# Adding the experts' rows in DRAM: scatters that add into three parts in turn

**Profiler page.** The page is one execution under the profiler, slowest core; times in us unless marked ns, Lnnn a source line. Parts: engine busy times, 40 slices in busy tenths (PEclk is TensorE's granted clock), DMA queues, the critical chain, the costliest instruction groups (busy, mean ns, idle before and its releaser), DMA issues.

```text
span 748.5 us, 19824 instructions
## 1 busy us (share of the span) xinstructions
PE 681.6 (91%) x4772; PEld 513.6 (69%) x4773; DVE 494.9 (66%) x2297; ACT 447.8 (60%) x1140; POOL 389.9 (52%) x468
## 2 busy tenths in 40 slices
PE   6699999999999999993859999999999999979990
PEld 6357777777777777762437888888888788835550
DVE  1578888888888888862345565666656566537784
ACT  1268888888888888862205666766676666610100
POOL 3001555556555555554533565656565556547666
PEclk9699999999999999996889999999999999989996
DMA  9996222222222222232375554555555455349984
GB/s 289 312 295 210 77 75 74 74 74 75 76 76 75 76 74 74 74 116 82 110 219 158 153 157 147 161 156 158 162 156 159 141 163 158 97 175 316 325 278 141
DMA packets 73834, 111.61 MB, mean 149 GB/s; under 512 B 11447, under 2 KB 56380, under 8 KB 73793
## 3 DMA queue, kind: packets, MB, share of 16 engines
q1 hardware_dynamic: 57088, 72.15, 32.1%
q0 software_dynamic: 14592, 36.87, 13.6%
q10 hardware_dynamic: 2112, 2.10, 0.9%
HBM read 63.47 MB, written 51.78 MB: 154 GB/s over the span
## 4 chain that ended last, share of the span: by engine, by line
PE 82%; DMA 5%; issue 4%; DVE 2%; SPq 2%; POOL 2%; ACT 1%; POOLq 0%; DVEq 0%; ACTq 0%
PE ps L785 18%; PE ps L807 9%; PE ps L716 8%; PE ps L657 6%; PE ps L626 4%; PE ps L800 4%; PE ps L640 4%; PE ps L721 4%; PE ps L620 4%; PE ps L700 3%; PE ps L676 2%; PE ps L667 2%; PE ps L794 2%; PE ps L634 2%; PE ps L684 2%
## 5 line engine op out<-in xcount | busy, mean ns | idle before, releaser
L551 POOL DMA_INDIRECT pair_rows<-work,dest x160 | 157.6, 985 | 120.8 <-issue 94.7
L785 PE MATMUL ps<-w,work 128*128 x640 | 165.9, 382 | 0.8 <-ACT work L929 0.3
L528 POOL DMA_INDIRECT slots<-row,slot_i x128 | 126.0, 984 | 62.9 <-issue 54.7
L785 PEld LDWEIGHTS ps<-w,work 128*128 128x128 f32 x640 | 121.7, 191 | 19.2 <-issue 2.9
L807 PE MATMUL ps<-w2e,work 128*128 x320 | 96.0, 382 | 0.7 <-DVE work L1227 0.5
L1227 DVE COPY work<-ps 128x128 f32<-128x128 f32 x160 | 46.8, 293 | 74.8 <-PE ps L794 73.1
L936 ACT ACTIVATE work<-ps,wt 128x256 f32<-128x256 f32 x160 | 75.9, 474 | 14.6 <-PE ps L807 2.4
L926 ACT ACTIVATE work<-ps 128x128 f32<-128x128 f32 x160 | 44.4, 278 | 63.7 <-PE ps L785 63.7
L929 ACT COPY work<-ps 128x256 f32<-128x256 f32 x160 | 59.6, 373 | 25.0 <-PE ps L800 17.1
L832 ACT ACTIVATE work<-ps 128x1024 f32<-128x1024 f32 x64 | 65.5, 1023 | 11.0 <-PE ps L626 10.8
L800 PE MATMUL ps<-ident,work 128*128 128x128 f32 x320 | 61.9, 276 | 8.2 <-DMA work<-slots 8.2
(11 more groups left out here) (178 smaller groups left out, 1405.6 us busy)
## 6 DMA issues: line engine op xcount, KB each, us to landing
work<-slots SPq DMA_DIRECT2D x160, 136.0 KB
w<-pair_rows SPq DMA_DIRECT2D x32, 512.0 KB, 4.7
w2e<-in_L_ffn_W_dram SPq DMA_DIRECT2D x1, 4096.0 KB, 22.4
h2T_dram<-work SPq DMA_DIRECT2D x32, 128.0 KB, 1.7
out_dram<-w SPq DMA_DIRECT2D x32, 128.0 KB, 3.6
x_all<-in_L_attn_x_dram SPq DMA_DIRECT2D x3, 1280.0 KB, 12.9
pair_rows<-work,dest POOLq DMA_INDIRECT x160
slots<-no_row SPq DMA_DIRECT2D x17, 136.0 KB, 3.2
```

Source lines behind the costliest of these rows:

```text
L528: gp.indirect_dma_start(slots, bass.IndirectOffsetOnAxis(ap=slot_i[:, t5.p, k:k + 1], axis=0), row[:, t5.p, :], None).then_inc(scattered[t ...
L551: gp.indirect_dma_start(pair_rows, bass.IndirectOffsetOnAxis(ap=dest[:, q, :], axis=0), yb[:, q % 4, :], None, bounds_check=N * TOPK - 1, ...
L785: mm = pe.matmul(ps[:, 2 + q % 2, 0:2 * HE], xbT[:, q, j, :], w13[:, ds(e, 1), j, :].rearrange("p o n -> p (o n)"), start=(j == 0), stop=( ...
```

**Timings so far.**

| what | value |
|---|---|
| median of 3 runs | 750.81 us (749.87 to 751.68) |
| profiled execution: its time, its span | 750.16 us, 748.5 us |
| TensorE busy | 681.6 us, 91% |
| VectorE, ScalarE, GpSimd busy | 494.9, 447.8, 389.9 us |
| modulation rows on TensorE (L597), on the chain that ended last | from 12.33 us, 4.18 us |
| VectorE's wait after them, then the two products with the gate rows (L970, L972) | from 16.54 us, 1.22 us each |
| VectorE: `q_max` of the first tile (L1106) | starts at 29.09 us |
| span 392 to 655 us (experts): TensorE busy, DMA share | 260.63 of 263 us, 0.50 |
| span 675 to 700 us (rest of the shared expert): TensorE busy, DMA share | 25.00 of 25 us, 0.96 |
| one scatter of a block on GpSimd (L551) | 985 ns, 160 times |
| HBM read, written | 63.47 MB, 51.78 MB |

**Computes.**

```python
mod = (_silu(c) @ wmod).reshape(2, 6, 1, -1)
sa, ca, ga, sb, cb, gb = (mod[:, i] for i in range(6))      # ga, gb kept at least 0.25 from zero
h = layernorm(x) * (1 + ca) + sa
x = x + ga * attention(h)
xf = (layernorm(x) * (1 + cb) + sb).reshape(4096, 256)
weights, indices = top_k(softmax(xf @ Wg), 4)
for e in range(32):
    tok, w = tokens of expert e, their weights
    y = y.at[tok].add(swiglu(xf[tok], W1[e], W2[e], W3[e]) * w)
x = x + gb * (y + swiglu(xf, Ws1, Ws2, Ws3))
```

**Change tried.** Instead of one row for each token and choice, the experts' results are added into `sums`, three parts of 4096 rows. Block b adds to part b mod 3, and its scatter waits until that of block b - 3 has finished. The parts are set to zero during the attention. In the end three rows of each token are loaded, by three transfers. Besides, the 32 clears are shared by three queues (8 GpSimd, 12 ScalarE, 12 SyncE, before 16 GpSimd and 16 SyncE), the table's steps come ahead of VectorE's products of the shared expert, one product of the shared expert goes ahead of the attention's last step, and the products for the modulation rows and what VectorE does with them go behind the first tile's `q`.

```diff
-        pair_rows = dram("pair_rows", [N * TOPK, D])
+        sums = dram("sums", [SUMS * N, D])                 # SUMS = 3
 ...
         def keep(ta, t0, t1, t2, t3, t4, t5):              # SyncE, each tile
+            sp.dma_start(sums[ds(SUMS * P * t4.n, SUMS * P), :].rearrange("(k p) d -> p k d", p=P),
+                         no_row[:, 0:D].unsqueeze(1).to_broadcast([P, SUMS, D])).then_inc(s["sums_in"], 16)
 ...
-            with sp.Fori(TAILS // 4, E // 4) as i:         # TAILS = 16
+            with sp.Fori((POOL_TAILS + ACT_TAILS) // 4, E // 4) as i:    # 8, 12
                 clear_tails(sp, Table(sp, tail_i, E * REGION - P), Count(sp, i, 4, 0, {}), s["nobody_in"])
 ...
             def load_pairs(n, t):
-                ge(sp, s["y_half_d"], n - 3)
-                sp.dma_start(pr[:, t, :, :].rearrange("p k d -> p (k d)"), pairs_of[ds(P * n, P), :]).then_inc(pr_in[t], 16)
+                ge(sp, s["y_sum_d"], n - 3)
+                for k in range(SUMS):
+                    sp.dma_start(pr[:, t, k, :], sums[ds(P * n + k * N, P), :]).then_inc(pr_in[t], 16)
 ...
             def scatter(b0, b1, b2, b3, b4, r):            # GpSimd
                 q = (r - 4) % SLOTS
-                ge_all(gp, (s["yb_d"], b4 + 1), (s["dest_d"], b4 + 1))
-                gp.indirect_dma_start(pair_rows, bass.IndirectOffsetOnAxis(ap=dest[:, q, :], axis=0), yb[:, q % 4, :], None,
-                                      bounds_check=N * TOPK - 1, oob_is_err=False).then_inc(yb_sent[q % 4], 16)
+                before = (q - SUMS) % 4
+                ge_all(gp, (s["yb_d"], b4 + 1), (s["dest_d"], b4 + 1), (yb_sent[before], 4 * (b4 - SUMS - before) + 16))
+                gp.indirect_dma_start(sums, bass.IndirectOffsetOnAxis(ap=dest[:, q, :], axis=0), yb[:, q % 4, :], None,
+                                      bounds_check=SUMS * N - 1, oob_is_err=False, compute_op=ALU.add).then_inc(yb_sent[q % 4], 16)
+            gp.wait_ge(s["sums_in"], 16 * NT)
 ...
-            for b in range(B):                             # TensorE: from ahead of the tiles ...
-                modulation_rows(b)
 ...
+                    if isinstance(t0.n, int) and t0.n == 0:    # ... to behind the first tile's q
+                        all_modulation_rows()
 ...
             shared_gate(0, 0)                              # ScalarE, after the attention
+            act.wait_ge(s["tail_i_d"], 1)
+            clear_four(POOL_TAILS, POOL_TAILS + 4)
             shared_gate(0, 1)
+            clear_four(POOL_TAILS + 4, POOL_TAILS + ACT_TAILS)
 ...
-            shared_act(0, [0])                             # VectorE, after the attention
+            blocks_of_experts()
+            shared_act(0, [0])
+            experts_of_blocks()
+            rows_of_blocks()
             shared_act(0, [1])
-            blocks_of_experts()
             shared_out(0)
             shared_act(1, [0])
-            experts_of_blocks()
-            rows_of_blocks()
+            table_out()
             shared_act(1, [1])
-            table_out()
 ...
-                    dve.scalar_tensor_tensor(out=is_e[:, :], in0=xb[:, r, EXPERT:EXPERT + TOPK], scalar=eb,
-                                             in1=choice_no[:, :], op0=ALU.is_equal, op1=ALU.mult,
-                                             accum_out=nth_choice[:, r % 2, :]).then_inc(s["nthc_d"], 1)
 ...
-                    dve.tensor_tensor(y_half[:, t % 2, :, :], pr[:, t, 0:2, :], pr[:, t, 2:4, :], ALU.add).then_inc(s["y_half_d"], 1)
+                    dve.tensor_tensor(y_half[:, t % 2, :], pr[:, t, 0, :], pr[:, t, 1, :], ALU.add).then_inc(s["y_half_d"], 1)
```

More of the change, by code:

```diff
@@ L45 @@
 NOWHERE = 1 << 20
+SUMS = 3
 WHOLE = float(1 << 23)
@@ L219, in adaln_kernel @@
         region_of = sb("region_of", [P, E])
-        choice_no = sb("choice_no", [P, TOPK])
         block_no = sb("block_no", [P, 2])
@@ L280, in adaln_kernel @@
         act_bT = view(4, P); yb = view(4, D)
-        is_e = sb("is_e", [P, TOPK]); is_e_w = sb("is_e_w", [P, TOPK]); nth_choice = sb("nth_choice", [P, 2, 1])
+        is_e_w = sb("is_e_w", [P, TOPK])
         wt = sb("wt", [P, SLOTS, 1]); dest = sb("dest", [P, SLOTS, 1], I32)
@@ L291, in weights_view @@
             return next_part(w13_area, w13_end, dims)
-        pr = weights_view(4, TOPK, D); y_half = weights_view(2, 2, D); y_sum = weights_view(4, D); y_gated = weights_view(2, D)
+        pr = weights_view(4, SUMS, D); y_half = weights_view(2, D); y_sum = weights_view(4, D); y_gated = weights_view(2, D)
         out_t = weights_view(4, D)
@@ L298, in adaln_kernel @@
         flat = ps[:, :, :].rearrange("p b n -> p (b n)")
-        names = """c_in wmod_first_in wmod_in w_in wo_in wg_in shared_in experts_in tails_in nobody_in const_a const_done
+        names = """c_in wmod_first_in wmod_in w_in wo_in wg_in shared_in experts_in tails_in act_tails_in nobody_in const_a const_done sums_in
             tanh_done silu_twice silu_done wide_done modcol_mm modcol_done row_mods_mm gate_steps modrow_done
@@ L311, in adaln_kernel @@
             g_mm u_mm gate_s_d act_s_d z_mm ws2_gated_d x2_d
-            xbT_mm xbT_d up_mm gate_d actb_d actT_mm actT_d down_mm yb_d wt_d nthc_d dest_d
+            xbT_mm xbT_d up_mm gate_d actb_d actT_mm actT_d down_mm yb_d wt_d dest_d
             y_half_d y_sum_d y_gated_d out_d""".split()
         s = {n: sem(n) for n in names}
+        array_at = sb("array_at", [P, NB // SUMS + 1, SUMS])
         x_in = [sem(f"x_in{i}") for i in range(4)]
@@ L326, in adaln_kernel @@
         out_rows = out.rearrange("b s d -> (b s) d")
-        pairs_of = pair_rows.rearrange("(t k) d -> t (k d)", k=TOPK)
         x_parts = (0, 2, 12, 22, NT)
         GROUPS = NT // 4
-        TAILS = E // 2
+        POOL_TAILS, ACT_TAILS = 8, 12
         EARLY = 2
@@ L436, in _ @@
                 sp.wait_ge(scattered[p], 16 * TOPK * NT // 2)
-            sp.wait_ge(s["tails_in"], 16 * TAILS)
-            sp.wait_ge(s["nobody_in"], 16 * (1 + E - TAILS))
+            sp.wait_ge(s["tails_in"], 16 * POOL_TAILS)
+            sp.wait_ge(s["act_tails_in"], 16 * ACT_TAILS)
+            sp.wait_ge(s["nobody_in"], 16 * (1 + E - POOL_TAILS - ACT_TAILS))
             sp.wait_ge(s["table_d"], 3)
@@ L493, in _ @@
             gp.iota(region_of[:, :], [[REGION, E]], base=0, channel_multiplier=0, allow_small_or_imprecise_dtypes=True)
-            gp.iota(choice_no[:, :], [[1, TOPK]], base=0, channel_multiplier=0, allow_small_or_imprecise_dtypes=True)
+            gp.iota(array_at[:, :, :], [[0, NB // SUMS + 1], [N, SUMS]], base=0, channel_multiplier=0, allow_small_or_imprecise_dtypes=True)
             gp.iota(block_no[:, :], [[P, 2]], base=0, channel_multiplier=1, allow_small_or_imprecise_dtypes=True)
@@ L497, in _ @@
             for p in range(2):
-                gp.iota(row[:, p, META:META + 1], [[0, 1]], base=(p - 2) * TOPK * P, channel_multiplier=TOPK,
+                gp.iota(row[:, p, META:META + 1], [[0, 1]], base=(p - 2) * P, channel_multiplier=1,
                         allow_small_or_imprecise_dtypes=True)
@@ L542, in _ @@
             gp.wait_ge(s["tail_i_d"], 1)
-            with gp.Fori(0, TAILS // 4) as i:
+            with gp.Fori(0, POOL_TAILS // 4) as i:
                 clear_tails(gp, Table(gp, tail_i, E * REGION - P), Count(gp, i, 4, 0, {}), s["tails_in"])
@@ L599, in modulation_rows, with all_modulation_rows @@
                     mm.then_inc(s["row_mods_mm"], 1)
-            pe.wait_ge(s["wmod_in"], 16)
-            pe.wait_ge(s["wide_done"], 1)
-            for b in range(B):
-                modulation_rows(b)
-            pe.wait_ge(s["wT_done"], 1)
[L605 to L611, removed]
+            def all_modulation_rows():
+                pe.wait_ge(s["wmod_in"], 16)
+                pe.wait_ge(s["wide_done"], 1)
+                for b in range(B):
+                    modulation_rows(b)
+                for i in range(2):
+                    for o in range(KD):
+                        for j in range(KD):
+                            at = (3 + i) * D + P * o
+                            mm = pe.matmul(ps[:, S_BANK, 4 * i + 2 * o:4 * i + 2 * o + 2], wmod_sb[:, j, at:at + P], c_silu[:, j, :],
+                                           start=(j == 0), stop=(j == KD - 1))
+                mm.then_inc(s["modcol2_mm"], 1)
+            pe.wait_ge(s["wT_done"], 1)
             def scores(t1):
                 if isinstance(t1.n, int) and t1.n == 0:
-                    pe.wait_ge(s["wo_done"], 1)
+                    pe.wait_ge(s["sums_clear"], 1)
                     pe.wait_ge(s["wg_in"], 16)
@@ L649, in to_rank, with shared_up @@
                 return mm
-            def shared_up(g, p, turn, hc, part=early):
+            def shared_up(g, p, turn, hc, part=early, products=range(2)):
                 rows = part[0]
@@ L654, in shared_up @@
                 ge(pe, s["act_s_d"], 2 * g + (hc - 1))
-                for m, wsb, done in ((0, ws1_sb, "g_mm"), (2, ws3_sb, "u_mm")):
```

(41 more changed lines are left out.)

**Forecast.** The prediction took the clears' chain to bound the transition and TensorE to set the pace in experts and sums. Transition -6, experts 0, sums -3 and zeroing +1 made -8 us: 750.8 becomes 743 us, range 736 to 772 us.

**After the run.** Change in run time: +5.2%.

The changed kernel takes 788.79 us (median of 3 runs, 788.35 to 790.19) against 750.81 us: 1.0518 times as long, 95% interval 1.0494 to 1.0543. Its profiled span is 786.7 us, before 748.5 us.

What follows compares the result with a forecast made beforehand.

Steps and rivals of the forecast that it cites:

- the term of the experts' stretch: Experts: TensorE sets the pace at 1.62 us a block, the adding scatter just fits within three blocks; put at 0.
- 4.1 to 4.6 us: Experts: estimated adding scatter from start to landing, 3.1 us plain plus 1 to 1.5 us, against 4.87 us available.
- The way named to the other side: Experts: adding scatter exceeds 4.87 us; at 5.5 us, 1.83 us a block, about 776 us; chance of slower 0.37.
- The transition: From the counts to the last clear landed: earlier and fewer SyncE clears take 6 us off, not 7.
- dropping four of SyncE's sixteen clears: Transition: with 12 clears instead of 16, SyncE's share, 14 us for 16, ends 3.5 us sooner.
- The zeroing: Attention: 12.6 MB of zeros delay the last scatters to `slots` by about 1 us.
- moving the modulation products: Start: the products leave it, but VectorE's gate products then wait for them ahead of the first `q_max`; put at 0.
- The sums: End of the kernel: fewer bytes and a shorter first addition save about 1.5 us at either end, 3 us.
- the 8 us of the forecast: Whole kernel: the net gain, -6 - 3 + 1 = -8 us, from 750.8 to 743 us.

**Why the prediction was wrong.**

The prediction was 743 us, in a range of 736 to 772 us, with faster as the likeliest; measured were 788.79 us. Direction and range both missed.

**The main cause: adding makes the scatter a longer instruction on GpSimd, and GpSimd became the engine that sets the pace of the experts.** A plain scatter of 128 rows occupies GpSimd for 0.98 us, an adding one for 1.56 us, and at least 0.30 us pass before the next. That is 1.28 us and 1.86 us for each block, against 1.62 us that TensorE needs. From the first of the 160 scatters to the last it took 301.1 us instead of 261.3 us, 39.8 us more; the usual spacing, 1.86 instead of 1.62 us, makes 38 us of that over the 159 intervals. The whole stretch of the experts grew by 39.3 us. With the adding alone taken out of the changed kernel, it took 745.77 us instead of 788.79 us; with the adding (and the zeroing that it needs) alone put into the kernel before, that took 797.81 us instead of 750.3 us. In both the pace went with the adding: 1.62 us without, 1.86 us with it.

**The step that failed** is the term of the experts' stretch, which was put at 0. The prediction took the adding as 1 to 1.5 us more from start to landing, worked out that 4.1 to 4.6 us fit into the three blocks, 4.87 us, that a scatter has until it is waited for, and stopped there. Three transfers can be in flight at once, but their instructions run on GpSimd one after another: the budget for what GpSimd does is one block, 1.62 us. In the profile before, 0.98 us of busy time and 0.30 us of pause left 0.34 us of it, and the adding took 0.58 us. Two readings would have shown how narrow that was: the mean time of one scatter against the spacing of TensorE's products, and the 0.30 us pause between scatters that wait for nothing. What an adding scatter would take there no row of before could tell.

The landing came out near the forecast by luck. The last scatter of the kernel before landed 2.12 us after its start, the last of the changed kernel 2.69 us after its start; each is 1.13 us after its instruction's end. For these last scatters, then, all of the 0.57 us that adding costs lies in GpSimd's own time. The 1 to 1.5 us of the prediction came from no row, and it set them on GpSimd's 0.98 us plus 2.12 us, though the 2.12 us already hold the 0.98 us. In the whole stream, with adding alone put into the kernel before, a scatter landed 4.0 us after its issue at the median and 6.4 us at most:

```profile
DMA to landing us min/median/max: 2.7/4.0/6.4
```

So the 4.1 to 4.6 us were about right for the usual scatter, out of two terms that were not, and they were checked against the budget that did not bind.

**The way named to the other side had the right stretch and nearly the right pace, and the wrong mechanism.** It let the wait for the scatter three blocks back set 1.83 us a block, for 776 us. With four parts and four in flight the scatters stayed 1.86 us apart and the kernel took 789.2 us, so the wait isn't what sets the pace; from the first scatter to the last it took some 2 us less (298.7 instead of 301.1 us), which a larger zeroing took back. Nor is it the bytes: with half of them in the adding scatters, the DMA share of the stretch fell from 0.82 to 0.61 and the scatters stayed 1.86 us apart (782.03 us).

**In these runs GpSimd's time went with the packets and not with the bytes.** With adding, its queue moved 35.77 MB in 29,568 packets; with plain scatters, 35.75 MB in 14,208. With half the bytes to add, 27.38 MB, there were again 29,568 packets, and the instruction again took 1.56 us. The Trainium skill, "DMA: Bandwidth & Descriptors", section "SWDGE vs HWDGE vs iDMA", says that the descriptors of a transfer issued from GpSimd are computed in software on that engine. This case's trace agrees so far: 1.56 us with all and with half the bytes, and 1.67 us for the first scatter, which found no earlier one in flight. That the additional packets are what takes the 0.58 us was argued from these counts and not tried by itself.

**The other terms**, by the profiles:

- The transition was to give 6 us and gave 3.9 us. Counted from ScalarE's last row, SyncE's first clear went out after 9.3 us instead of 13.1 us, 3.8 us where 3.5 us were forecast. But dropping four of SyncE's sixteen clears was to save 3.5 us more, and it saved 1.2 us: twelve took 12.8 us where sixteen had taken 14.0 us. With ScalarE's twelve issued beside them the median clear occupied either queue for 0.74 us, and before SyncE's for 0.34 us (smallest/median/largest in ns, SyncE before, then SyncE and ScalarE after):

```profile
L364 SPq DMA_DIRECT2D slots<-no_row x16: 332/335/997, 370.5 to 383.6; - x16
```

```profile
L364 SPq DMA_DIRECT2D slots<-no_row x12: 332/736/1196, 371.0 to 382.8; - x12
L364 ACTq DMA_DIRECT2D slots<-no_row x12: 337/736/1185, 371.0 to 382.9; - x12
```

  On the chain ScalarE's clears took the place of SyncE's: eight of them run between the gates of the first group and the second, and the last ended at 383.92 us; only then come the second group's gate, its products and a down product of 5.41 us on TensorE. That the two queues slowed each other was not tried by itself. (The last clear of the kernel before was issued at 383.55 us, where the chain's wait for its landing begins; the prediction named the one ahead of it, at 383.04 us.)
- The zeroing was to cost 1 us; start and attention together lost 4.3 us. At the start, the first tile's row is copied at 61.99 instead of 61.40 us, so moving the modulation products gained nothing: 0 was forecast, and about 0.6 us was lost. The rest goes with the zeroing: ScalarE's wait for the scatters to `slots` rose from 14.9 us to 20.8 us with 384 KB a tile, and to 35.2 us with 512 KB a tile in the kernel before, where nothing else in the attention was changed and its last row came 8.3 us later. With a fourth part in the changed kernel, which adds only zeros to the attention, 512 KB a tile again, the wait was 33.9 us and the last row came 4.7 us later than with three.
- The sums were to give 3 us and gave 1.5 us. The last load took 2.68 us instead of 4.55 us, as thought. At the beginning five issues of SyncE, 2.28 us, now stand ahead of a load of 3.26 us, where one issue stood before a load of 4.56 us. So the three transfers gained nothing at that end.
- In the profile with the adding alone taken out, the transition gave 5.0 us and the sums 3.0 us, and start and attention lost 4.8 us. Why transition and sums gave less with the adding is not shown. So without the adding the 8 us of the forecast came to about 4.5 us (745.77 against 750.3 us), mainly because the 1 us for the zeroing was too low.

The sum is 4.3 - 3.9 + 39.3 - 1.5 = 38.2 us, the difference of the spans (786.7 - 748.5 us).

**What to carry to other kernels.**

When a transfer is issued from GpSimd, give it two budgets: from start to landing, over as many blocks as are in flight, and its instruction plus the pause after it, over one block. Only the first grows with more buffers: with four in flight instead of three the scatters stayed 1.86 us apart. Before bytes are saved by letting the transfer do arithmetic, measure one such transfer on the engine that issues it, and look whether the bytes saved lie in a stretch that waits for bytes; here they lay where TensorE was busy for 25.00 of 25 us.

**What the runs showed of the hardware.**

- A scatter of 128 rows of 1 KB costs GpSimd 0.98 us plain and 1.56 us adding, 1.56 us also with rows of 512 B; the pause before the next is at least 0.30 us.
- For the last scatter of the stream adding did not lengthen the landing behind the instruction: 1.13 us in both kernels. It did keep the DMA engines busier: 24.8% of the span's time on this queue for the bytes that took 13.1% plain.
- Writes that nothing in the attention waits for are not free: zeros of 384 KB or 512 KB a tile held up scatters to another DRAM tensor, at a DMA share of 0.43 to 0.46 over the attention.
- Sharing DMA issues between two queues gained little: twelve clears on SyncE with twelve on ScalarE beside them took SyncE 12.8 us, and sixteen without ScalarE's 14.0 us; GpSimd issued eight and sixteen meanwhile.
- The count of HBM reads is 59.28 MB with adding scatters and with plain ones, so what an adding scatter reads in DRAM does not show in it.
